# A sort interleaved with gathers: one half of its words in SBUF, the other half in PSUM

### What does this kernel compute?

```python
# 12500 nodes, 400000 edges sorted by dst; src is unsorted
agg = zeros(12500, 64)
agg = agg.at[src].add(edge_attr_64)
agg = agg.at[dst].add(edge_attr_64)
x = layernorm(x + relu([x, agg] @ W1 + b1) @ W2 + b2)      # layer 0
sums = segment_sum(edge_attr_16, dst); cnt = segment_sum(1, dst)
x = layernorm(x + mlp([x, sums / max(cnt, 1), u]))          # layer 1
...                                                         # layers 2 and 3
```

### Which lines change?

Sort A gets a class of its own. After each comparison the words whose bit of the next comparison is 0 are written to one of two half-size SBUF buffers, the others to one of two half-size PSUM buffers, so that the next comparison reads one operand from each. For that a comparison is issued as two pairs of half-size instructions (four where the sign differs). Before a turn both halves go back to one SBUF buffer; after it ScalarE copies half of the turned words to SBUF and the other half is read where TensorE left it. PSUM is used whole, so the first chore also waits until the leftover sums are out of it. PER_SLOT goes from 4.3 to 4.9, and the cost put down for a comparison from 2.45 to 2.6.

```diff
--- before.py
+++ after.py
@@ -41,7 +41,7 @@
 FINE_TURN = 8
 ROWS_AT = 58
 CONSTS = 18
-PER_SLOT = 4.3
+PER_SLOT = 4.9
 LEFT_AT = 30
 SL = 5
 NS = 5
@@ -231,6 +231,104 @@
         v.wait_ge(self.back, self.banks * (e + 1))
 
 
+class SplitSorter:
+
+
+    def __init__(self, nc, k, name, lg, raw, keys, half, ctx):
+        self.nc, self.k, self.lg = nc, k, lg
+        self.raw, self.keys, self.half = raw, keys, half
+        self.steps = sort_steps(lg)
+        self.asked, self.flipped, self.back = (ctx.enter_context(nc.semaphore(f"{s}{name}"))
+                                               for s in ("asked", "flipped", "back"))
+        n = 1 << lg
+        self.turned = k.psf[:, 0:n]
+        self.upper = [k.psf[:, n + h * n // 2:n + (h + 1) * n // 2] for h in range(2)]
+        self.at = 0
+
+    def pairs(self, i):
+
+        n = 1 << self.steps[i][1]
+        if i == 0:
+            x = self.raw.rearrange("p (a h i) -> p a h i", h=2, i=n)
+            return x[:, :, 0, :], x[:, :, 1, :]
+        lo = self.half[self.at].rearrange("p (a i) -> p a i", i=n)
+        if self.steps[i - 1][0] == "turn":
+            return lo, self.turned.rearrange("p (a h i) -> p a h i", h=2, i=n)[:, :, 1, :]
+        return lo, self.upper[self.at].rearrange("p (a i) -> p a i", i=n)
+
+    def places(self, i):
+
+        j = self.steps[i][1]
+        lo, hi = self.pairs(i)
+        if i + 1 == len(self.steps) or self.steps[i + 1][0] == "turn":
+            y = self.keys.rearrange("p (a h i) -> p a h i", h=2, i=1 << j)
+            return [(0, lo, hi, y[:, :, 0, :], y[:, :, 1, :])]
+        b, to = self.steps[i + 1][1], (self.half[1 - self.at], self.upper[1 - self.at])
+        out = []
+        for g in range(2):
+            if b < j:
+                x = [v.rearrange("p a (g i) -> p a g i", g=2)[:, :, g, :] for v in (lo, hi)]
+                y = to[g].rearrange("p (a h i) -> p a h i", h=2, i=1 << b)
+                out.append((0, *x, y[:, :, 0, :], y[:, :, 1, :]))
+            else:
+                x = [v.rearrange("p (a g c) i -> p a g (c i)", g=2, c=1 << b - 1)[:, :, g, :] for v in (lo, hi)]
+                y = to[g].rearrange("p (a c h) -> p a c h", h=2, c=1 << b - 1)
+                out.append((g, *x, y[:, :, :, 0], y[:, :, :, 1]))
+        return out
+
+    def compare(self, v, s, i):
+
+        kind, j, sign = self.steps[i]
+        along, against = self.k.along[:, 0:1], self.k.against[:, 0:1]
+        work = []
+        if kind == "lanes":
+            lo, hi = self.pairs(i)
+            s.link(v.tensor_scalar(hi, hi, against, None, ALU.mult))
+        places = self.places(i)
+        by_sign = len(places) == 2 and j == 0
+        for g, lo, hi, low, high in places:
+            if kind == "first" and sign and not by_sign:
+                for h in range(2):
+                    x, y, l, u = (w.rearrange("p (b g) i -> p b g i", g=2)[:, :, h, :] for w in (lo, hi, low, high))
+                    work.append(((y, x) if h == 0 else (x, y), -1.0, l, u))
+            elif kind == "first":
+                work.append(((lo, hi) if g else (hi, lo), -1.0, low, high))
+            else:
+                work.append(((lo, hi), along if kind == "lanes" else None, low, high))
+        for (x, y), scale, low, high in work:
+            for out, op in ((low, ALU.min), (high, ALU.max)):
+                if scale is None:
+                    last = v.tensor_tensor(out, x, y, op)
+                else:
+                    last = v.scalar_tensor_tensor(out=out, in0=x, scalar=scale, in1=y, op0=ALU.mult, op1=op)
+                if out is not work[-1][3]:
+                    s.done(last)
+        if i + 1 < len(self.steps) and self.steps[i + 1][0] == "turn":
+            last.then_inc(self.asked, 1)
+        else:
+            s.link(last)
+        self.at = 1 - self.at
+
+    def flip(self, pe, e):
+
+        pe.wait_ge(self.asked, e + 1)
+        for a in range(0, 1 << self.lg, P):
+            last = self.nc.tensor.transpose(self.turned[:, a:a + P], self.keys[:, a:a + P], self.k.ident[:, :])
+        last.then_inc(self.flipped, 1)
+
+    def fetch(self, act, e):
+
+        n = 1 << [self.steps[i + 1][1] for i, st in enumerate(self.steps) if st[0] == "turn"][e]
+        act.wait_ge(self.flipped, e + 1)
+        act.copy(self.half[0].rearrange("p (a i) -> p a i", i=n),
+                 self.turned.rearrange("p (a h i) -> p a h i", h=2, i=n)[:, :, 0, :]).then_inc(self.back, 1)
+
+    def fetched(self, v, e):
+        v.wait_ge(self.flipped, e + 1)
+        v.wait_ge(self.back, e + 1)
+        self.at = 0
+
+
 def edges_01(nc, k, ins):
 
 
@@ -290,7 +388,8 @@
         ends_f = hflat[0:NB, 4 * P:6 * P].rearrange("h (a l) -> h a l", a=2)
 
         sortB = Sorter(nc, k, "B", LGB, bufsB, ctx)
-        sortA = Sorter(nc, k, "A", LGA, bufsA, ctx)
+        sortA = SplitSorter(nc, k, "A", LGA, bufsA[0], bufsA[1],
+                            [Xf[:, 2 * CA + h * CA // 2:2 * CA + (h + 1) * CA // 2] for h in range(2)], ctx)
 
         loaded, got, stored80, storedS = ([sem(f"{s}{q}") for q in range(NQ)]
                                           for s in ("loaded", "got", "stored80_", "storedS"))
@@ -498,6 +597,7 @@
                 b0, b1 = bufsA
                 i0, i1 = b0.bitcast(I32), b1.bitcast(I32)
                 v.wait_ge(sameS_ready, 1)
+                v.wait_ge(sums_ready, len(LEFTS))
                 length(1, codesB, CB, sortB.spare)
                 yield 1.3, None
                 v.wait_ge(l_rest, 32)
@@ -523,7 +623,7 @@
                         sortA.fetched(v, e)
                     else:
                         sortA.compare(v, s, i)
-                        yield 2.45, None
+                        yield 2.6, None
                 keys = sortA.keys
                 decode(idxA, keys, spareA, LGA, 0, CA, LEFT + CB)
                 yield 9.2, None
```

### What does the profiler show before the change?

One profiled execution on the slowest core, in us unless ns is written; L12 is line 12 of the kernel. 1 busy time (PEld: TensorE's weight loads), 2 busy tenths in 40 slices (PEclk: granted clock), 3 DMA queues, 4 the chain that ended last, 5 costly groups with the idle time before them and its releaser, 6 DMA issues. The chain is left out here.

```text
span 13239.5 us, 78693 instructions
## 1 busy us (share of the span) xinstructions
PE 2706.8 (20%) x12129; PEld 1928.6 (15%) x12156; DVE 6151.1 (46%) x21235; ACT 1294.2 (10%) x3683; POOL 9829.3 (74%) x10101
## 2 busy tenths in 40 slices
PE   2000001111100360000000000013444444444445
PEld 2000001111100230000000000002222322223232
DVE  8666547777753442222222222223555555555554
ACT  3011101111111230000000000000100001010101
POOL 7777757777777767777777777777777777777774
PEclk6555555555555675555555555555666666666665
DMA  6333334444444342222222222222222222222221
GB/s 168 101 101 102 102 98 118 118 118 118 117 118 117 115 144 63 67 63 67 67 63 67 63 67 63 67 54 51 65 65 67 66 66 65 65 65 65 66 66 32
DMA packets 731548, 1103.23 MB, mean 83 GB/s; under 512 B 240731, under 2 KB 347192, under 8 KB 730567
## 3 DMA queue, kind: packets, MB, share of 16 engines
q0 software_dynamic: 332944, 306.83, 12.5%
q1 hardware_dynamic: 231478, 567.25, 11.4%
q10 hardware_dynamic: 167040, 228.30, 5.7%
HBM read 548.64 MB, written 552.93 MB: 83 GB/s over the span
## 5 line engine op out<-in xcount | busy, mean ns | idle before, releaser
L130 POOL DMA_INDIRECT g<-in_edge_attr,idxs x3072 | 3119.5, 1015 | 1018.4 <-issue 856.8
L130 POOL DMA_INDIRECT msg<-Y,idx x3125 | 2965.0, 949 | 1015.6 <-issue 952.1
L130 POOL DMA_INDIRECT yg<-ytab,idx x3125 | 2949.8, 944 | 962.8 <-issue 950.2
L1420 DVE SCALAR_TENSOR_TENSOR run<-run,same,msg 128x64 f32<-128x64 f32 x3125 | 890.9, 285 | 3029.8 <-DMA msg<-Y,idx 2922.3
L485 DVE SCALAR_TENSOR_TENSOR run<-run,sameD 128x80 f32<-128x80 f32 x3072 | 911.6, 297 | 1578.3 <-DMA g<-in_edge_attr,idxs 1038.5
L1814 DVE SCALAR_TENSOR_TENSOR run<-run,same,ps 128x32 f32<-128x32 f32 x3125 | 775.0, 248 | 1636.0 <-PE ps L1708 1533.0
L1008 PE MATMUL ps<-tail,before 128*128 128x64 f32 (+2 forms) x10 | 2.8, 421 | 4575.7 <-PEq L1322 3930.5
L489 DVE SCALAR_TENSOR_TENSOR runS<-runS,sameS,g 128x64 f32<-128x64 f32 x3072 | 856.4, 279 | 0.3
L1797 DVE SCALAR_TENSOR_TENSOR zx<-zx,same,zs 128x32 f32<-128x32 f32 x3124 | 792.3, 254 | 136.5 <-DVE anew L1780 29.1
L1689 PE MATMUL ps<-eaT,W1e 128*128 128x512 f32 (+1 forms) x394 | 401.1, 1121 | 1972.2 <-DMA yg<-ytab,idx 1971.6
L1816 DVE SCALAR_TENSOR_TENSOR run<-run,anew,ps 128x32 f32<-128x32 f32 x3125 | 758.4, 243 | 0.0
(11 more groups left out here) (325 smaller groups left out, 6042.2 us busy)
## 6 DMA issues: line engine op xcount, KB each, us to landing
R<-run SPq DMA_DIRECT2D x390, 320.0 KB, 2.3
R<-run SPq DMA_DIRECT2D x195, 512.0 KB, 2.7
R<-run SPq DMA_DIRECT2D x124, 800.0 KB, 3.8
v<-in_edge_attr ACTq DMA_DIRECT2D x384, 256.0 KB
RA<-runS SPq DMA_DIRECT2D x256, 256.0 KB, 3.0
Y<-tab SPq DMA_DIRECT2D x98, 512.0 KB
msg<-Y,idx POOLq DMA_INDIRECT x3125, 2.4
Z<-zeros SPq DMA_DIRECT2D x125, 400.0 KB, 4.2
```

The lines of the kernel that those rows point to most:

```text
L130: eng.indirect_dma_start(out=out, out_offset=None, in_=table, in_offset=bass.IndirectOffsetOnAxis(ap=index, axis=0)).then_inc(sem, 16)
L1420: ins_ = v.scalar_tensor_tensor(out=run[:, q, t, :], in0=prev, scalar=same[:, q, t:t + 1], in1=msg[:, q, t, :], op0=ALU.mult, op1=ALU.add)
```

### How long did it take before?

| | |
|---|---|
| median of 3 runs | 13239.03 us (13237.73 to 13240.3) |
| the profiled execution's own time | 13241.2 us |
| its span | 13239.5 us |
| GpSimd busy | 9829.3 us (74%) |
| VectorE busy | 6151.1 us (46%) |
| TensorE busy | 2706.8 us (20%) |
| ScalarE busy | 1294.2 us (10%) |
| gathers in the loop of slots, L130 g<-in_edge_attr,idxs, x3072 | 3119.5 us, 1015 ns each |

### What happened to the run time?

Faster: a run takes 1.2% less time than it did.

The changed kernel takes 13065.17 us (median of 4 runs, 13063.22 to 13160.62), the kernel before, run with it, 13239.67 us; the ratio of the means, which counts the longest execution too, is 0.9883 with a 95% interval of 0.9845 to 0.9921. The difference of the medians is 174.5 us, and their ratio 0.9868.

What follows compares the result with a forecast made beforehand. GpSimd's gathers were taken as the bound during the second sort: two-SBUF-operand comparisons cost 186 us over 112 slots now and 17 us afterwards, so 169 us less gives 13,073 us, range 13,045 to 13,135.

Steps and rivals of the forecast that it cites:

- Where the bound lies: Slots of the second sort: GpSimd's gathers set the pace, gapless but for 0.30 us of issue; VectorE waits for their landing.
- What stretches a gather: Second sort: two SBUF operands of a comparison cost 0.207 us per gather, 1.66 us per slot, against the histogram.
- The sum: Sort's slots: 112 x 1.66 = 186 us now, 17 us afterwards; the difference, 169 us, lies on GpSimd's path.
- some 10 that still pay after the change: Preparation, first comparison and decoding, about 10 slots, still pay for two SBUF operands: 17 us.
- What the change adds: VectorE in the sort's slots: comparison about 2.4 us becomes 2.6; a slot holds about 9 us, under GpSimd's 10.0.
- The waits for a turn: VectorE in the sort's slots: an occasional wait of some 5 us for a turn, counted in its load.
- one held-up gather a slot: Sort's slots: the one gather per slot that meets the comparisons takes 2.76 us instead of 0.94.
- fewer slots alone would give 15 us: Milder miss: comparisons writing PSUM or keeping one SBUF operand still hold gathers up; some 15 us gained; within 0.2% given 0.05.
- the strongest rival: Split instructions much slower on PSUM; VectorE passes 12 us a slot and bounds; about 13,290 us; slower by over 0.2%: 0.03.

### Why was the prediction right?

The main cause: a long instruction of VectorE (1.22 us in the sort) that reads two tensors from SBUF holds up a gather that GpSimd starts under it, GpSimd's gathers set the pace of the slots, and the change takes one of the two tensors out of SBUF for nearly every comparison. The gathers' busy time fell by 170.8 us (3119.5 to 2948.7) with their gaps unchanged, and the kernel by 174.5 us (13239.67 to 13065.17). With the upper half of the words kept in SBUF and all else of the change in place, the kernel was back where it had been, 1.0002 times the kernel before (0.9982 to 1.0022).

- **Where the bound lies.** The prediction took GpSimd for the bound while the second sort runs, since its gathers follow each other with 0.30 us of issue only and VectorE waits for their landing. Right: in the kernel before the scans waited 261.7 us for gathers between 500 and 1400 us (groups of instructions, the last column is idle time), and with the change the gathers' last start moved forward by 171.4 us and the kernel's median by 174.5.

```profile
L485 DVE SCALAR_TENSOR_TENSOR run<-run,sameD 128x80 f32<-128x80 f32 x613 | 182.1, 297 | 299.2 <-DMA g<-in_edge_attr,idxs 261.7 <-issue 37.3
```

- **What stretches a gather.** It compared the sort (1159 ns a gather, two SBUF operands) with the histogram (952 ns, one operand in PSUM, VectorE no less busy) and took the difference for the price of the operands. Right, and shown from both sides: comparisons with a PSUM operand left the gathers at 968 ns, and the histogram with both operands in SBUF brought its gathers from 953 to 1359 ns and moved the last gather of the slots back by 599 us. The Trainium skill says this on the page "SBUF — State Buffer", section "Who interferes with whom": VectorE's second SBUF input comes through a read interface that it shares with GpSimd, so such an instruction contends with a GpSimd instruction that reads SBUF. The traces here agree, with 2.76 us for a gather that usually takes 0.94; the gathers read their row numbers from an SBUF tile. Two SBUF tensors are not the whole of what the traces show, though: TENSOR_SCALARs with a single int32 tensor in SBUF hold gathers up as well (4.02 us under a pair of them), and the scans, which read two SBUF tensors in 0.28 to 0.30 us, hardly do (0.94 to 1.09 us for a gather among them).
- **The sum.** 112 slots at 1.66 us, less some 10 that still pay after the change, gave 186 - 17 = 169 us; 171 us were measured in the slots. The terms hold one by one: in the trace of before 111 slots hold pieces of the sort, and 117 of the first 1024 gathers take over 1.2 us, together 191 us more than at the usual 0.944 (1.72 us a slot). In the changed kernel 17 of them are left, 21 us: two before the first piece at 313 us, eight in the preparation and the first comparison, until 341 us, and seven in the decoding and what follows it, from 1272 us.
- **What the change adds.** Twice as many instructions, half the size, were put at 692 ns each and found at 682 to 688; a comparison, put at 2.6 us, takes 2.51 where it took 2.39, and VectorE was to stay under GpSimd's pace. Right: a gather's usual length and gap are kept, and VectorE was busy 315.31 of the 400 us from 500 to 900 us, where eight gathers take 10 us. The waits for a turn, put at some 5 us, are at most 4.9 us (11 waits in the changed kernel from 300 to 1300 us, 21.3 us in all).
- **What was off.** The price was taken as one held-up gather a slot, whatever the slot holds, so that fewer slots alone would give 15 us. Near the old budget that held: with the change's budget on the old sort, 103 slots, the gathers of the sort's slots gave back 14.6 us. With a budget of 6.0 us, in 79 slots, they gave back 23.6 us instead of 53: a slot pays for its first comparison, and a fuller one often for a later one too. This didn't hurt the sum, in which almost all slots stop paying. And the time given for the strongest rival, PSUM so slow that VectorE takes 12 us a slot, does not follow: with 103 slots of 12 us for 112 of 11.66, and the rest of the 128 at 10, it comes to some 20 us more than before, about 13,260 us and not 13,290. Nothing else rests on it.

How a gather gets through between two comparisons of the same slot is not settled: with three comparisons in a slot one that starts 0.06 us ahead of VectorE's next instruction keeps its length and one that starts 0.06 us behind it doesn't (0.96 and 1.98 us); the timelines show the order but not what decides it.

### What carries over to other kernels?

When one engine sets the pace with many equal instructions, compare their mean length between stages before looking at gaps: 1159 against 952 ns, at the same 0.30 us of issue, was worth 171 us and showed in no list of waits. Where GpSimd issues gathers under long VectorE work, give VectorE's two-input instructions one operand in PSUM if PSUM is free; twice as many instructions cost nothing on the path as long as VectorE stays under the gathers' pace. Making them shorter is no substitute (the half-size instructions with both operands in SBUF gave nothing, 1.0002), and packing them into fewer slots gave 15 to 24 of the 171 us. Look at the single-tensor instructions too: the long int32 TENSOR_SCALARs here hold gathers up without a second tensor.

### What did the runs show of the hardware beyond that?

A held-up gather can wait for several VectorE instructions in a row, not only for one. In a run with the changed kernel in which the histogram read both operands from SBUF, by two instructions of 1.79 and 2.29 us back to back, the gather that began 0.6 us into the first took 4.20 us and ended 0.81 us after the second. The same 0.81 or 0.82 us lie between the end of the last instruction and that of the gather under a comparison of the kernel before (2.76 us), under four half-size instructions with all words in SBUF (2.89 us), and in the changed kernel under the two TENSOR_SCALARs (4.02 us) and under one instruction with two int32 tensors (3.97 us). But not every run holds a gather to its end: the scans follow each other as closely, and a gather that starts among them takes at most 1.09 us in the kernel before (up to 1700 us).

The Trainium skill, "SBUF — State Buffer", section "Who interferes with whom", also tells of a probe in which `tensor_tensor` did not stall a DMA, and infers as the reason that descriptor generation needs the write interface only. For the indirect gathers here, which read their row numbers from SBUF, the measurement is otherwise: 2.76 to 4.20 us under TENSOR_TENSOR in place of 0.94.

The node stage behind the slots took 467 us in one profiled execution and 554 us in another with the same 1423 matmuls, at mean granted clocks of 0.83 and 0.67 of full speed, between the two levels of 1.2 and 2.4 GHz. In both it came straight after slots at 0.50, that is 1.2 GHz. Why the clock rose less in one isn't shown.
